# Exact score widths and a PE-transposed window branch in a two-layer mixture-of-experts and sparse-attention kernel

**Trace summary.** One profiled execution on the slowest core, in us unless ns is written; L12 is line 12 of the kernel. 1 busy time (PEld: TensorE's weight loads), 2 busy tenths in 40 slices (PEclk: granted clock), 3 DMA queues, 4 the chain that ended last, 5 costly groups with the idle time before them and its releaser, 6 DMA issues.

```text
span 373.7 us, 12654 instructions
## 1 busy us (share of the span) xinstructions
PE 290.3 (78%) x4683; PEld 247.0 (66%) x4683; DVE 250.9 (67%) x730; ACT 204.1 (55%) x446; POOL 259.1 (69%) x403
## 2 busy tenths in 40 slices
PE   1778496899999999960599799687977978877570
PEld 0655375899999999960245688566766856665560
DVE  6885633333333333412988968999999999999951
ACT  2513536254444545431238867778876987887400
POOL 4277778666656566676679366799988988899720
PEclk9999989699999999995579969989897998999695
DMA  8999772269999999517100125600000000000000
GB/s 263 371 356 361 182 276 80 58 195 273 288 315 326 314 339 325 151 26 195 39 0 0 9 22 41 47 4 20 11 11 11 11 10 11 11 11 11 11 11 21
DMA packets 82331, 46.86 MB, mean 125 GB/s; under 512 B 38638, under 2 KB 80149, under 8 KB 82017
## 3 DMA queue, kind: packets, MB, share of 16 engines
q1 hardware_dynamic: 78912, 41.75, 40.0%
q0 software_dynamic: 3072, 4.25, 3.6%
q10 hardware_dynamic: 288, 0.10, 0.1%
HBM read 36.01 MB, written 10.58 MB: 125 GB/s over the span
## 4 chain that ended last, share of the span: by engine, by line
PE 30%; POOL 23%; DVE 15%; issue 15%; DMA 10%; SPq 2%; ACT 1%; POOLq 1%; DVEq 0%; ACTq 0%
PE psum L1225 28%; POOL rope L554 10%; DVE arena L1142 7%; POOL xs_rows L437 6%; DMA xs_rows<-arena 4%; DVE arena L1150 3%; POOL yt_rows L464 3%; DMA arena<-xs_rows 2%; DMA yt_rows<-arena 2%; POOL arena L554 2%; PE psum L1343 2%; DMA arena<-yt_rows 1%; POOL arena L568 1%; POOL arena L571 1%; SPq L403 1%
## 5 line engine op out<-in xcount | busy, mean ns | idle before, releaser
L1225 PE MATMUL psum<-arena 128*32 128x36 f32 (+9 forms) x3978 | 219.3, 250 | 22.6 <-DVE arena L1150 11.0
L1225 PEld LDWEIGHTS psum<-arena 128*32 128x32 f32 (+3 forms) x3978 | 195.9, 149 | 40.8 <-issue 17.5
L554 POOL TENSOR_TENSOR rope<-rope,arena 128x64 f32<-128x64 f32 x156 | 82.0, 556 | 13.1 <-DVE arena L1142 11.7
L464 POOL DMA_INDIRECT yt_rows<-arena x64 | 60.3, 942 | 37.0 <-issue 20.1
L948 DVE TENSOR_TENSOR arena<-arena,psum 128x224 f32<-128x224 f32 x64 | 24.9, 389 | 59.7 <-ACT arena L679 54.9
L1142 DVE TENSOR_REDUCE arena<-rope 128x4 f32<-128x64 f32 x156 | 47.4, 357 | 3.4 <-ACT rope L782 3.4
L679 ACT ACTIVATE arena<-psum 128x224 f32<-128x224 f32 x64 | 22.9, 357 | 48.2 <-PE psum L1225 45.3
L782 ACT ACTIVATE rope<-psum 128x512 f32<-128x512 f32 (+4 forms) x52 | 36.4, 701 | 20.7 <-DVE arena L1150 12.6
L437 POOL DMA_INDIRECT xs_rows<-arena x32 | 32.5, 1015 | 17.0 <-issue 9.1
L1150 DVE STREAM_TRANSPOSE arena<-rope 128x512 f32<-128x512 f32 (+4 forms) x52 | 43.2, 831 | 0.0
L788 ACT ACTIVATE rope<-rope 128x512 f32<-128x512 f32 (+4 forms) x52 | 38.0, 731 | 5.3 <-POOL rope L554 4.8
(11 more groups left out here) (164 smaller groups left out, 379.1 us busy)
## 6 DMA issues: line engine op xcount, KB each, us to landing
arena<-in_L_ffn_w_dram SPq DMA_DIRECT2D x64, 256.0 KB, 4.5
arena<-in_L_ffn_wo_dram SPq DMA_DIRECT2D x32, 256.0 KB, 5.4
xs_rows<-arena SPq DMA_DIRECT2D x1, 3640.0 KB, 14.5
arena<-xs_rows SPq DMA_DIRECT2D x16, 227.5 KB, 4.8
rope<-in_c_rope_dram SPq DMA_DIRECT2D x1, 2048.0 KB, 9.2
arena<-yt_rows SPq DMA_DIRECT2D x8, 256.0 KB, 4.5
x<-in_L_attn_x_dram SPq DMA_DIRECT2D x4, 256.0 KB, 4.3
yt_rows<-arena POOLq DMA_INDIRECT x64
```

What stands on the lines that cost most here:

```text
L464: pool.indirect_dma_start(yt[:, :], bass.IndirectOffsetOnAxis(ap=xg.bitcast(I32)[0:CAP, b, u % QB, D:D + 1], axis=0), ysb[0:CAP, u, :], No ...
L554: pool.tensor_tensor(sl[:, :, lo:hi], sl[:, :, lo:hi], mx[:, s % SR, b, :].unsqueeze(2).to_broadcast([P, HG, hi - lo]), ALU.subtract).then ...
L1225: return pe.matmul(out, lhsT, rhs, start=start, stop=stop, skip_group_check=True)
```

**Old kernel.**

| | before |
|---|---|
| time, median of 3 runs (lowest to highest) | 384.82 us (378.11 to 386.53) |
| time of the profiled execution | 375.57 us |
| its span | 373.7 us |
| busy over the span: PE, DVE, ACT, POOL | 290.3, 250.9, 204.1, 259.1 us |
| stretch 170 to 190 us (before the projections): PE busy, granted clock | 7.54 us, 0.50 |
| stretch 214 to 222 us (first attention steps): DVE, ACT, PE busy, granted clock | 5.28, 7.39, 7.37 us, 0.61 |
| stretch 250 to 270 us: DVE, POOL, PE, ACT busy | 19.76, 18.64, 17.05, 16.46 us |
| stretch 330 to 350 us: DVE, POOL, ACT, PE busy | 19.79, 18.16, 15.78, 13.73 us |
| ACT table load between gates and exponentials (at 216.78 us) | 1.28 us |
| DVE 128x512 f32 product of two SBUF operands (at 207.65 us) | 0.69 us |
| POOL issue of scattered rows, 18.5 to 60.4 us of the chain of waits | 32 issues, 1.015 us mean |

**Computes.**

```python
# layer 0
xn = _layernorm(x)
x = x + linear_attention(xn, W) * _silu(experts_top2_of_64(xn))
# layer 1: 16 heads of 8, blocks of 16 tokens, 128 blocks, window 32
xn = _layernorm(x)
q, k, v = _rope(xn @ Wq), _rope(xn @ Wk), xn @ Wv
ck = einsum('bnkd,k->bnd', k_blocks + pe, wk_comp)   # compressed keys
cv = einsum('bnkd,k->bnd', v_blocks + pe, wv_comp)   # compressed values
a_comp = masked_softmax(q @ ck, block wholly in the past)
a_sel  = masked_softmax(q @ k[8 tokens of each of the 2 best blocks], causal)
a_win  = masked_softmax(q @ k, the last 32 tokens)
g = softmax(xn @ Wg + bg)
s = (g[0] * a_comp @ cv + g[1] * a_sel @ v_sel + g[2] * a_win @ v) @ Wo + bo
h = xn @ weight @ aux_weight1 @ aux_weight2
out = x + s * _silu(tanh(h + bias))
```

**Patch.**

- Scores are laid out as window (64), selected (16), compressed (2s+1 for step s) instead of selected, compressed padded to a multiple of 32, window. Copy, maximum, subtraction and exponential use the exact width. One bf16 mask table holds window and selected masks for all 64 steps; it is 10,244 bytes per partition instead of 3,264. Two masked copies of the keys replace four.
- POOL writes the subtracted window scores to a ring of three buffers of their own. PE transposes them (two 128x128 transposes per step), and ACT takes their exponential out of PSUM. DVE transposes only the selected and compressed part.
- DVE spreads the queries, one instruction per tile; ACT spread them before, four instructions per tile.
- PE has extra 128x128 multiplications at several waits, whose results nothing reads.
- Compressed values are made in steps 4, 14, 26, 42 and 58.
- silu(y) becomes 0.5 y (1 + tanh(y/2)). Both tanh are taken in steps 1 to 8 by ACT, and DVE multiplies.
- The clearing of the dispatch buffer is issued on ACT's queue, and the layer 0 weights are loaded after it. DVE places the first tokens one piece of work earlier.

```diff
-EXP_LAG, PT_LAG = 2, 3
+EXP_LAG, PT_LAG, TURN_LAG = 2, 3, 2
 VW_HALF = NSUB // 4
-CV_STEPS = (2, 3, 4, 5, 6)
+CV_STEPS = (4, 14, 26, 42, 58)
+GATE_STEPS = (1, 3, 5, 7)
...
+def branches_at(s):
+    w = WIN + SELN
+    return (WIN, w), (w, w + 2 * s + 1), (0, WIN)
...
             def subtract(s):
-                w = comp_width(s // SPT)
                 pool.wait_ge(mx_set, 3 * (s + 1))
-                sl = sc[s % SR][:, 0:HG * (w + WIN)].rearrange("p (h c) -> p h c", h=HG)
-                for b, (lo, hi) in enumerate(((0, SELN), (SELN, w), (w, w + WIN))):
+                sl = sc[s % SR]
+                if s >= WS:
+                    pool.wait_ge(tw_mm, s - WS + 1)
+                pool.tensor_tensor(ws[:, s % WS, :, :, :].rearrange("p v h c -> p h v c"),
+                                   sl[:, :, 0:WIN].rearrange("p h (v c) -> p h v c", v=2),
+                                   mx[:, s % SR, 2, :].unsqueeze(2).unsqueeze(3).to_broadcast([P, HG, 2, 32]),
+                                   ALU.subtract).then_inc(sub_set, 1)
...
-            def gate_outer(lo, hi):
-                act.wait_ge(tanh_set, hi)
-                act.activation(s0[:, lo * G:hi * G, :], s0[:, lo * G:hi * G, :], ACT.Silu).then_inc(fgate_set, 1)
...
+            def gate_half(g):
+                act.wait_ge(tanh_set, g + 1)
+                if g >= 2:
+                    act.wait_ge(fgate_set, g - 1)
+                act.activation(halves[:, g % 2, :].rearrange("p (t d) -> p t d", t=G), s0[:, g * G:(g + 1) * G, :], ACT.Tanh,
+                               scale=0.5).then_inc(half_set, 1)
...
             def take_scores(s):
-                w = comp_width(s // SPT) + WIN
+                w = MV + 2 * s + 1
                 act.wait_ge(sc_mm, s + 1)
                 if s >= SR:
                     act.wait_ge(pt_set, s - SR + 1)
-                act.activation(sc[s % SR][:, 0:HG * w].rearrange("p (h c) -> p h c", h=HG),
-                               scores_at(s)[:, :, 0:w], ACT.Copy).then_inc(sc_cp, 1)
+                act.activation(sc[s % SR][:, :, 0:w], scores_at(s)[:, :, 0:w], ACT.Copy).then_inc(sc_cp, 1)
             def exponentials(s):
-                w = comp_width(s // SPT) + WIN
+                w = MV + 2 * s + 1
                 act.wait_ge(sub_set, 3 * (s + 1))
-                act.activation(sc[s % SR][:, 0:HG * w], sc[s % SR][:, 0:HG * w], ACT.Exp, scale=SCALE).then_inc(p_set, 1)
+                act.activation(sc[s % SR][:, :, WIN:w], sc[s % SR][:, :, WIN:w], ACT.Exp, scale=SCALE).then_inc(p_set, 1)
+            def window_exponentials(s):
+                act.wait_ge(tw_mm, s + 1)
+                if s >= TR:
+                    act.wait_ge(pv_mm, s // SPT - 1)
+                act.activation(pw[:, s % TR, :, :].rearrange("p v c -> p (v c)"), psum[:, 7, 0:2 * P], ACT.Exp,
+                               scale=SCALE).then_inc(pw_set, 1)
...
             def turn_probs(s):
-                nb = HG * (comp_width(s // SPT) // 32 + 2)
+                nb = comp_width(s // SPT) // 32
                 dve.wait_ge(p_set, s + 1)
+                dve.wait_ge(pads_set, 2 + min(s + 1, SR))
                 if s >= TR:
                     dve.wait_ge(pv_mm, s // SPT - 1)
-                dve.transpose(pt[:, s % TR, 0:nb, :],
-                              sc[s % SR][:, 0:nb * 32].rearrange("p (a b) -> p a b", b=32)).then_inc(pt_set, 1)
+                dve.transpose(pt[:, s % TR, :, 0:nb, :],
+                              sc[s % SR][:, :, WIN:WIN + nb * 32].rearrange("p h (a b) -> p h a b", b=32)).then_inc(pt_set, 1)
+            def spread_q(i):
+                if i >= 2:
+                    dve.wait_ge(sc_mm, SPT * (i - 1))
+                dve.tensor_tensor(q4[:, i % 2, :, :, :],
+                                  q2[:, i * P:(i + 1) * P].rearrange("p (s q) -> p s q", s=SPT).unsqueeze(2).to_broadcast([P, SPT, 4, SUB]),
+                                  q4m.unsqueeze(1).unsqueeze(3).to_broadcast([P, SPT, 4, SUB]), ALU.mult).then_inc(q4_set, 1)
...
+            def output_gate(g):
+                dve.wait_ge(half_set, g + 1)
+                dve.scalar_tensor_tensor(out=s0[:, g * G:(g + 1) * G, :], in0=halves[:, g % 2, :].rearrange("p (t d) -> p t d", t=G),
+                                         scalar=1.0, in1=s0[:, g * G:(g + 1) * G, :], op0=ALU.add, op1=ALU.mult).then_inc(fgate_set, 1)
...
+            def keep_warm(bank, n):
+                for _ in range(n):
+                    mm(psum[:, bank, 0:P], ident, ident)
...
+            pe.wait_ge(yg_in[0], 32)
+            keep_warm(5, 6)
             pe.wait_ge(yg_in[NG - 1], 32)
             mm(last, ident, yg[:, NT - G:, 0, :], stop=False)
             mm(last, ident, yg[:, NT - G:, 1, :], start=False).then_inc(ysum_mm, 1)
             pe.wait_ge(rot_set, 4)
+            keep_warm(5, 5)
+            pe.wait_ge(rstd2_set, 1)
+            keep_warm(5, 3)
...
+            pe.wait_ge(f_set, 2)
+            keep_warm(7, 4)
...
-                mrow = mask[:, 16 if s == 0 else s % 16, :]
-                both = [(slice(64 * a, 64 * a + 64), 2 * a, scores_at(s)[:, 2 * a:2 * a + 2, :]) for a in range(2)]
-                for r, h, o in both:
-                    mm(o[:, :, 0:SELN], bfc[r, 0, :], selm[r, s, :].unsqueeze(1).to_broadcast([64, 2, SELN]), stop=False)
-                for r, h, o in both:
-                    mm(o[:, :, w - 32:w + WIN], bfc[r, 0, :], mrow[r].unsqueeze(1).to_broadcast([64, 2, MV]), start=False, stop=False)
-                for r, h, o in both:
-                    mm(o[:, :, 0:w], lhs[r], kc4[r, h:h + 2, 0:w], start=False, stop=False)
-                for r, h, o in both:
-                    ins = mm(o[:, :, w:w + WIN], lhs[r], kw[r, h:h + 2, s * SUB:s * SUB + WIN], start=False)
+                both = [(slice(64 * a, 64 * a + 64), scores_at(s)[:, 2 * a:2 * a + 2, :]) for a in range(2)]
+                for r, o in both:
+                    mm(o[:, :, 0:MV], bfc[r, 0, :], steps_mask[r, s, :].unsqueeze(1).to_broadcast([64, 2, MV]), stop=False)
+                for r, o in both:
+                    mm(o[:, :, WIN + w - 1:WIN + w], bfc[r, 0, :], edge[r].unsqueeze(1).to_broadcast([64, 2, 1]), start=False, stop=False)
+                for r, o in both:
+                    mm(o[:, :, WIN:WIN + w], lhs[r], kc2[r, :, 0:w], start=False, stop=False)
+                for r, o in both:
+                    ins = mm(o[:, :, 0:WIN], lhs[r], kw[r, :, s * SUB:s * SUB + WIN], start=False)
                 ins.then_inc(sc_mm, 1)
+            def turn_window(s):
+                pe.wait_ge(sub_set, 3 * s + 1)
+                if s >= 1:
+                    pe.wait_ge(pw_set, s)
+                for v in range(2):
+                    ins = pe.transpose(psum[:, 7, v * P:(v + 1) * P], ws[:, s % WS, v, :, :].rearrange("p h c -> p (h c)"), ident)
+                ins.then_inc(tw_mm, 1)
...
-                        ins = mm(oj[:, 2, :], pb[:, nb + v, :], vw[:, vw_block(i * SPT + j + v), h, :, :].rearrange("p c d -> p (c d)"),
-                                 start=False, stop=v == 1)
...
+                if s < PV_AT:
+                    keep_warm(7 if s == 0 else 4, 2 if s < 2 else 1)
```

More of the change, by code:

```diff
@@ L61 @@
 WIN = 64
+WS = 3
 VR = HD + 1
@@ L66 @@
 V_BANK = (5, 3, 5, 5)
-MV = 32 + WIN
-ARENA = 38900
+MV = WIN + SELN
+SCW = KCW + WIN
+ARENA = 35300
 C_ID, C_BM, C_RS, C_HM, C_E, C_THR, C_TRI, C_QP, C_TOK, C_Q4, C_J, C_CV = [
-    sum((128, 4, 2, 4, 64, MAX_ROUNDS - 1, 128, 64, 16, 4, 8)[:i]) for i in range(12)]
+    sum((128, 4, 2, 2, 64, MAX_ROUNDS - 1, 128, 64, 16, 4, 8)[:i]) for i in range(12)]
 C_ONE = C_CV + 4 * P
@@ L139, in recurrent_two_layers @@
         bfc = sb("bfc", [P, 3, P], BF16)
-        mask = sb("mask", [P, 17, MV], BF16)
+        mask = sb("mask", [P, NSUB * MV + 2], BF16)
         rounds_i = sb("rounds_i", [P, 1], I32)
@@ L228, in recurrent_two_layers @@
         sc += [sc_more[:, r, :] for r in range(SR - in_rope)]
+        sc = [slot.rearrange("p (h c) -> p h c", h=HG) for slot in sc]
         q4 = carve([P, 2, SPT, 4, SUB])
         mx = carve([P, SR, 3, HG])
-        selm = carve([P, NSUB, SELN], BF16)
+        steps_mask = mask[:, 0:NSUB * MV].rearrange("p (s c) -> p s c", c=MV)
+        edge = mask[:, NSUB * MV:NSUB * MV + 1]
         gates = carve([P, NT, 3])
@@ L381, in _ @@
             sp.dma_start(rope[:, :, :], c_rope.rearrange("a p s -> p a s")).then_inc(rope_in, 16)
-            sp.dma_start(mask.rearrange("p a b -> p (a b)"), c_mask.bitcast(BF16)).then_inc(mask_in, 16)
+            sp.dma_start(mask[:, :], c_mask.bitcast(BF16)).then_inc(mask_in, 16)
             sp.wait_ge(scattered, 16 * 2 * NT)
@@ L409, in _ @@
                     at = vw_block(j + 1)
-                    for a in range(4):
-                        sp.dma_start(vw[a * 32:(a + 1) * 32, at + lo:at + hi, :, a, 0:HD],
-                                     vn2[j * SUB:(j + 1) * SUB, lo:hi, :].rearrange("p t (h a d) -> p t h a d", h=HG, a=4)[:, :, :, a, :]
```

(58 more changed lines are left out.)

98 lines of the change are left out of this document (56 added, 42 removed).

**After the run.** The kernel now needs 3.1% more time.

| | before | after |
|---|---|---|
| median | 381.47 us (376.57 to 386.53, 4 runs) | 405.03 us (386.37 to 419.56, 4 runs) |
| ratio, 95% interval | | 1.031 (1.024 to 1.037) |
| profiled execution, its span | 375.57, 373.7 us | 390.84, 389.0 us |
| transfers of routed rows begin | 62.68 us | 67.35 us |
| first statistics of layer 1 | 180.18 us | 187.63 us |

The change made the kernel 3.1% slower.

A forecast was written before the change was run, and what follows sets the result against it. The prediction took DVE to bound the attention loop, and PE and ACT its start. Gains of 7, 5, 3 and perhaps 0.5 us summed to 15 to 16 us off 384.8, giving 369 us, range 357 to 379 us.

The forecast's parts named there:

- DVE bounds the loop, and each step gets 0.16 us shorter on it: Attention loop: DVE, busy 19.76 of 20 us, is the bound; net 0.16 us less per step, 10 us, counted as 7.
- Compressed values leave the first steps: Loop's start, bound by PE and ACT: compressed values, gates and the 1.28 us table load stop delaying scores; 5 us gain.
- Extra multiplications raise the clock: Ahead of the projections: extra multiplications should raise the clock earlier; counted as 3 us gain.
- The earlier clearing gives 0.5 us: Routing, said to stay bound by POOL's 32 issues: clearing earlier gives perhaps 0.5 us.
- The other side: Attention loop: PE becomes the bound at about 2.4 us per step, ACT's window exponential waiting; about 386 us, no separate chance.
- The larger mask hides: Routing: the larger mask, about 0.9 MB more, should hide behind POOL's 32 issues.
- The sum starts from 384.8 us: Whole kernel: the time from which the predicted gains of 15 to 16 us were taken off.

**Why the prediction was wrong.**

The main cause of the slower time is this: the change moved the compressed values to steps 14, 26, 42 and 58 of the attention loop and into the PSUM bank of the projections, and in three of these steps PE must wait until DVE has read the last projection. PE then waits for DVE and soon DVE for PE, so that the loop drains. With only those three waits put back into a kernel that made the compressed values early, the part of the loop from step 24 rose from 92.2 to 104.0 us; in the kernel that makes the compressed values there as well it is 109.5 us. In the changed kernel itself, moving the compressed values to steps 4 to 8 took it from 110.0 to 97.5 us. The lowest whole time then fell only from 386.4 to 384.9 us; it took twelve buffer slots for window probabilities in place of eight besides to reach 372.7 us. The second cause lies ahead of the loop, where 7.5 us of the 15.3 us between the two profiles are lost, 4.7 of them in the start.

- **DVE bounds the loop, and each step gets 0.16 us shorter on it, 10 us, of which I counted 7.** The saving per instruction was right: the transpose fell from 964 to 697 ns. The size too: with the waits out of the way and twelve slots of window probabilities instead of eight, the loop takes 138.3 us against 146.1 before, 7.8 us less. But in the changed kernel the loop takes 154.0 us. The step that failed is adding up each engine's work and leaving out the order. A step's busy times say what the loop could take if nobody waits; they don't say how many steps PE is ahead, and what a wait on DVE in PE's order costs. From step 24 on DVE was idle for 18.0 us after the change and for 4.5 us before it. Its work also fell by less than the sum has it: 95.8 us busy before, 92.0 after, and 86.7 with the compressed values early and twelve slots, mostly because products of two SBUF operands took longer beside POOL's subtractions (one kind took 0.29 to 1.10 us).
- **Compressed values leave the first steps; I counted this among 5 us of gain and nothing against it.** The gain at the start was 2.9 us (the first eight steps took 14.1 us against 17.0). With the compressed values back in steps 4 to 8 these steps took 18.1 us, so the gates and the table load that left them brought nothing that shows. The cost where the compressed values went was 12.5 us from step 24 on. This was the larger half of the same miss: the change brought a new wait on the read of the projection, and I priced only what was taken away.
- **Extra multiplications raise the clock, 3 us.** The clock part is right in kind: the first four 128x512 multiplications took 1.99 us instead of 3.78, and without any of the extra multiplications the way to the loop was 1.7 us longer. Yet from the first statistics of layer 1 to the first maximum it took 35.6 us against 35.4. A table load of 1.28 us moved from behind the first copy of scores to a place ahead of all projections, on the chain; and a conversion of two numbers on DVE took 1.96 us instead of 0.16. I missed both.
- **The earlier clearing gives 0.5 us.** The transfers of routed rows began 4.7 us later. Sent beside the loads of x, the clearing delayed the fourth group of x to 15.5 us, and DVE's order had that group's statistics ahead of the first placement. With the old start put back (queue, order of the loads and placement together) the first scatter came at 19.4 us again instead of 24.3 in the changed kernel, and the lowest time fell by 4.4 us, the second lowest by 5.9 us. That rests on two executions each; the first statistics of layer 1 came 3.9 us earlier on average of two profiles than in five with the new start.
- **The other side: PE becomes the bound at 2.4 us per step, with ACT's window exponential waiting for it, 386 us.** The time was near (386.4 and 390.8 us), and the loop did take 2.41 us per step, but that was luck. The mechanism was another. PE's new work was not the bound: with all of it the loop ran in 138.3 us. The wait of the window exponential is real but not the cause: twelve slots instead of eight alone moved the stretch from step 24 only from 110.0 to 109.5 us. It costs 5.3 us once the late compressed values are gone, 4.5 us of it as longer DVE instructions.
- **The larger mask hides.** No run tested it alone. With the old start and the larger mask the transfers of routed rows began at 62.39 us against 62.68, so no cost shows up to there.
- **The sum starts from 384.8 us.** The kernel before took 375.9 and 375.1 us at its lowest in the later rounds, so this start of the sum was some 9 us high; the 15 us off it did not come at all.

From the first transfers of routed rows to the first statistics of layer 1, where the diff changes nothing inside the expert loop, it took 117.5 us before the change and 119.5 to 121.9 us in all seven profiles with it. The cause stays open.

Undoing the late compressed values, the eight slots for window probabilities and the start together turned the change from 1.031 into 0.982 (0.973 to 0.991) of the time before. That is the gain that the rest of the change holds.

**What to carry to other kernels.**

When a change spreads work over a pipelined loop, list for each moved piece what it now waits for, and ask how many steps ahead of that engine its own engine runs. Here a wait on the step just before drained the loop three times, and cost more (11.8 us) than the idle time that the waiting engine showed (7.2 us): the granted clock fell for 3.4 us behind two of the waits, and DVE's products then took longer beside POOL's subtractions. So compare also the busy time of the same instructions, and not only the waits. A large transfer put on a second queue is not free: here a load issued next to it came 12.7 us after its issue, so check whether the chain begins there. Price a moved table load by where it lands, and not by whether one was removed.

**What the runs showed of the hardware.**

- **DVE held by POOL.** In the timeline of the kernel after, a conversion of two numbers lasts as long as POOL's clearing of the score buffers:

```profile
215.96 2.07 POOL L563 MEMSET rope<- 128x572 f32 x4
...
216.59 1.96 DVE L1112 CAST arena<-arena 1x2 f32<-1x2 uint32 x1
217.98 0.54 POOL L563 MEMSET arena<- 128x540 f32 x1
```

The cast ends at 218.55 us and the last clearing at 218.52; before the change, with no clearing beside it, it took 0.16 us. No run took the clearings away. In the loop it is the product that applies the gate to the output. These rows are of the kernel with the three waits put back alone, DVE and then POOL:

```profile
331.45 0.87 DVE L1240 SCALAR_TENSOR_TENSOR arena<-arena,s 128x128 f32<-128x128 f32 x1
```

```profile
331.06 1.10 POOL L578 TENSOR_TENSOR arena<-arena 128x64 f32<-128x64 f32 x2
```

There the product began 0.39 us behind POOL's pair of subtractions. In the kernel without the waits the same product began 0.03 us ahead of them, DVE and then POOL:

```profile
319.63 0.29 DVE L1240 SCALAR_TENSOR_TENSOR arena<-arena,s 128x128 f32<-128x128 f32 x1
```

```profile
319.66 1.24 POOL L578 TENSOR_TENSOR arena<-arena 128x64 f32<-128x64 f32 x2
```

In the changed kernel this product took 0.79 to 1.10 us in five places, and in each it ended 0.14 to 0.16 us after the long subtraction beside it. The Trainium skill, SBUF — State Buffer, "Who interferes with whom", says that a VectorE instruction with two SBUF inputs contends with a GpSimd instruction that reads SBUF, and that a cast can do so too in a two-port mode. The product agrees with that. The cast does so only in part: the clearings beside it read nothing from SBUF, it outlasted three of them and ended with the fourth, and no run shows in which mode it ran.
- **The clock can stay low under a busy PE.** With the compressed values early and the eight slots of the change, the profile had a granted clock of 0.50 (1.2 GHz) from 225 to 295 us, while PE was busy 9.35 to 10.00 of each 10 us. Ahead of it, from 205 to 215 us, PE was busy for 10.00 of 10 us at a clock of 1.00, and from 215 to 225 us for 7.67. In the changed kernel the same two stretches had 10.00 and 7.65 us, and the clock stayed at 1.00 for another 83 us. What starts and ends such a stretch was not found.
